# Gate product, transposes and up product in another order in each slot of an expert layer

## What was changed

TensorE makes the twelve gate matmuls, then the transposes of the slot in front, then the twelve up matmuls, and then the down product as before. A new semaphore tells ScalarE that the gate is done, and silu waits for that one; VectorE's multiply waits for silu and for up. The wait for the bank of up stands ahead of up.

```diff
@@ semaphores
-        s_gu, s_silu, s_a = sems("s_gu", "s_silu", "s_a")
+        s_gate, s_gu, s_silu, s_a = sems("s_gate", "s_gu", "s_silu", "s_a")
@@ scalar, slot
-                    a.wait_ge(s_gu, s.n + 1)
+                    a.wait_ge(s_gate, s.n + 1)
@@ vector, slot
                     v.wait_ge(s_silu, n)
+                    v.wait_ge(s_gu, n)
@@ tensor
-            def gate_up_high(s, e):
+            def product(w, dst, s, e):
+
+                for k in range(KD):
+                    for a_, wh in ((HI, HI), (HI, LO), (LO, HI)):
+                        mm = pe.matmul(dst[s.par][:, 0:s.width], ht[:, s.hpar, a_, k, :], weights(w, s, e, k, wh),
+                                       start=(k == 0 and a_ == wh), stop=(k == KD - 1 and a_ == LO))
+                return mm
+
+            def gate(s, e):
...
                 if s.c >= 2:
                     pe.wait_ge(s_silu, s.n - 1)
+                product(wg, p_g, s, e).then_inc(s_gate, 1)
+
+            def up(s, e):
+
+                if s.c >= 2:
                     pe.wait_ge(s_a, s.n - 1)
-                for k in range(KD):
-                    for wh in (HI, LO):
-                        for w, dst in ((wg, p_g), (wu, p_u)):
-                            pe.matmul(dst[s.par][:, 0:s.width], ht[:, s.hpar, HI, k, :], weights(w, s, e, k, wh),
-                                      start=(k == 0 and wh == HI), stop=False)
-
-            def gate_up_low(s, e):
-
-                for k in range(KD):
-                    for w, dst in ((wg, p_g), (wu, p_u)):
-                        mm = pe.matmul(dst[s.par][:, 0:s.width], ht[:, s.hpar, LO, k, :], weights(w, s, e, k, HI),
-                                       start=False, stop=(k == KD - 1))
-                mm.then_inc(s_gu, 1)
+                product(wu, p_u, s, e).then_inc(s_gu, 1)
@@ tensor, slot
                     if s.c:
-                        gate_up_high(s, e)
+                        gate(s, e)
...
                 if s and s.c:
-                    gate_up_low(s, e)
+                    up(s, e)
```

More of the change, by code:

```diff
@@ L1368, in _ @@
             pe.wait_ge(s_wfree, 6)
-            gate_up_high(Slot(0), None)
-            gate_up_low(Slot(0), None)
+            gate(Slot(0), None)
+            up(Slot(0), None)
             transpose_h(T - 1)
```

## The computation

```python
h = x @ W.T + (x @ A[idx].T) @ B[idx].T * s[idx]
shared = silu(h @ Ws_gate) * (h @ Ws_up) @ Ws_down
scores = softmax(h @ W_router); vals, ids = top_k(scores, 2)
he = silu(h @ We_gate[e]) * (h @ We_up[e])          # for each expert e
routed = sum over the two e of vals * (he @ We_down[e])
out = x + routed + shared
```

## Baseline

| | |
|---|---|
| time, median of 3 runs (lowest to highest) | 1040.58 us (1038.54 to 1043.68) |
| profiled execution, its own time and its span | 1036.55 us, 1034.8 us |
| TensorE matmul busy, share of the span | 1001.3 us, 97% |
| VectorE, ScalarE, GpSimd busy | 550.3, 552.5, 318.5 us |
| TensorE busy from 235 to 320 us | 81.75 of 85.00 us |
| TensorE busy from 320 to 430 us | 109.92 of 110.00 us |
| TensorE busy from 430 to 460 us | 29.25 of 30.00 us |
| TensorE busy from 460 to 900 us | 439.99 of 440.00 us |
| TensorE busy from 1000 us to the end | 29.09 of 34.80 us |

### One profiled run, no edit

The page is one execution under the profiler, slowest core; times in us unless marked ns, Lnnn a source line. Parts: engine busy times, 40 slices in busy tenths (PEclk is TensorE's granted clock), DMA queues, the critical chain, the costliest instruction groups (busy, mean ns, idle before and its releaser), DMA issues.

```text
span 1034.8 us, 22540 instructions
## 1 busy us (share of the span) xinstructions
PE 1001.3 (97%) x7451; PEld 617.9 (60%) x7452; DVE 550.3 (53%) x1448; ACT 552.5 (53%) x779; POOL 318.5 (31%) x422
## 2 busy tenths in 40 slices
PE   4999999899999999999999999999999999999997
PEld 3566666555565666666666666666666666665554
DVE  6888887377676666563333333333333333355544
ACT  4777777443565554445555555555555555433332
POOL 1010003000777510024444444444444444222000
PEclk8999999999999999999999999999999999999999
DMA  6576676614245533124444444444444444456211
GB/s 179 161 235 233 229 230 230 223 51 146 64 128 159 124 120 108 55 61 82 81 83 83 84 84 82 81 81 81 82 84 88 81 81 82 70 172 186 79 61 41
DMA packets 67034, 120.71 MB, mean 117 GB/s; under 512 B 13608, under 2 KB 23992, under 8 KB 66456
## 3 DMA queue, kind: packets, MB, share of 16 engines
q0 software_dynamic: 19216, 46.31, 23.4%
q1 hardware_dynamic: 47768, 73.70, 22.1%
HBM read 75.93 MB, written 52.71 MB: 124 GB/s over the span
## 4 chain that ended last, share of the span: by engine, by line
PE 75%; DVE 12%; DMA 6%; ACT 4%; issue 2%; SPq 1%; POOL 0%; ACTq 0%; DVEq 0%
PE ps L1300 26%; PE ps L1327 21%; PE ps L1307 14%; PE ps L1352 4%; PE ps L1188 4%; PE ps L1181 4%; DMA wu<-in_x_dram 3%; DMA wd<-in_L_ffn_We_down_dram 1%; DVE act L1136 1%; DMA ht_dram<-hturn 1%; ACT a L750 1%; DVE fsm L768 1%; PE ps L1246 1%; DVE wg L807 1%; DVE small L768 1%
## 5 line engine op out<-in xcount | busy, mean ns | idle before, releaser
L1300 PE MATMUL ps<-wu,ht 128*128 (+2 forms) x1080 | 324.1, 312 | 0.0
L1300 PE MATMUL ps<-wg,ht 128*128 (+2 forms) x1080 | 324.1, 313 | 0.0
L1327 PE MATMUL ps<-wd,at 128*128 128x512 f16 (+2 forms) x1183 | 277.7, 379 | 2.9 <-ACT at L737 2.9
L1136 DVE SCALAR_TENSOR_TENSOR act<-ps,cu,act 128x352 f32<-128x352 f32 (+2 forms) x135 | 78.8, 584 | 347.9 <-ACT act L744 347.8
L1327 PEld LDWEIGHTS ps<-wd,at 128*128 128x128 f16 (+1 forms) x1183 | 112.8, 98 | 129.1 <-issue 9.3
L750 ACT ACTIVATE a<-act,fsm 128x352 f16<-128x352 f32 (+2 forms) x135 | 78.9, 584 | 181.4 <-DVE fsm L784 181.4
L737 ACT ACTIVATE at<-ps 128x768 f16<-128x768 f16 x135 | 109.4, 810 | 115.3 <-PE ps L1352 115.0
L1307 PE MATMUL ps<-wu,ht 128*128 (+2 forms) x540 | 163.0, 313 | 0.0
L1307 PE MATMUL ps<-wg,ht 128*128 (+2 forms) x540 | 163.0, 312 | 0.0
L1300 PEld LDWEIGHTS ps<-wg,ht 128*128 128x128 f16 x1080 | 105.6, 98 | 56.0 <-issue 0.5
L1300 PEld LDWEIGHTS ps<-wu,ht 128*128 128x128 f16 x1080 | 105.7, 98 | 55.4
(11 more groups left out here) (198 smaller groups left out, 1083.4 us busy)
## 6 DMA issues: line engine op xcount, KB each, us to landing
wu<-in_x_dram SPq DMA_DIRECT2D x32, 256.0 KB, 4.4
h_dram<-h SPq DMA_DIRECT2D x32, 256.0 KB, 2.4
ht_dram<-hturn SPq DMA_DIRECT2D x32, 256.0 KB, 2.5
ht<-ht_dram SPq DMA_DIRECT2D x32, 256.0 KB, 3.5
acc<-in_x_dram SPq DMA_DIRECT2D x21, 256.0 KB, 2.8
sum_dram<-acc SPq DMA_DIRECT2D x21, 256.0 KB, 2.5
out_dram<-sum_dram POOLq DMA_DIRECT2D x21, 256.0 KB, 3.2
sum_dram<-in_x_dram POOLq DMA_DIRECT2D x12, 256.0 KB, 6.6
```

The lines of the kernel that those rows point to most:

```text
L1136: V.scalar_tensor_tensor(out=act[:, w_], in0=p_u[s.par][:, w_], scalar=col(cu, s.n), in1=act[:, w_], op0=ALU.mult, op1=ALU.mult).then_inc( ...
L1300: pe.matmul(dst[s.par][:, 0:s.width], ht[:, s.hpar, HI, k, :], weights(w, s, e, k, wh), start=(k == 0 and wh == HI), stop=False)
L1327: mm = pe.matmul(p_y[prev.par], at[0:rows, prev.par, a_, k, :], weights(wd, prev, e, k, b_)[0:rows], start=(m == 0), stop=(m == len(parts) ...
```

## Timing with the edit

The kernel needs nearly the same time, 0.39% less.

The changed kernel took 1034.74 us (median of 11 runs, 1032.09 to 1039.74) beside 1038.93 us for the kernel before, timed again with it (11 runs, 1037.42 to 1043.68). The ratio is 0.9961, with a 95% interval of 0.9944 to 0.9978: 0.39% less, 4.1 us, between 2.3 and 5.8.

A forecast was written before the change was run, and what follows sets the result against it. The prediction took TensorE to bound the kernel nearly everywhere behind the first slots. From 1040.6 us it took 0 for matmuls, 0 to 0.5 for transposes' waits and 1.5 to 2.5 for the down product: 1038.5 us, range 1035 to 1043.

The forecast's parts named there:

- The order costs no pitch: Gate and up matmuls on TensorE: twelve in a row into one PSUM bank cost the same per element, 0 us.
- Slack of the transposes stays near 1.0 us: Transposes waiting for the low half of a: chain and demand both move earlier, so 0 to -0.5 of 6.4 us.
- The down product waited 2.9 us for the copy: Before the down product: copy at gets 1.76 us of cover in place of 1.17, winning 1.5 to 2.5 us.
- 1040.6 less about 1.5 to 2.5 us: Whole kernel: the sum of the terms for matmuls, transposes' waits and down product, taken off the time before.
- Silu could be held up by a late copy: Slots with ScalarE late behind weight splits: strongest way to slower, 1048 us; slower by over 0.5% was given 0.07.
- 1038.5 us, 1035 to 1043: Whole kernel: forecast time and range; within 0.5% 0.84, faster by over 0.5% 0.09, slower by over 0.5% 0.07.

## Afterwards

### Why the prediction came out too small

**The cause of the measured gain.** Of the 4.1 us, about 3.4 are won in the 71 slots of routed experts, 0.048 us in each. Before, eight matmuls (8 x 149 ns = 1.19 us) lay between the transposes and the down product. That was too little cover: ScalarE's copy of the transposes to `at` ended too late for the first weight load of the down product to come early. In all 68 routed slots that were compared this load began at most 0.05 us ahead of its matmul; in the changed kernel it began 0.14 to 0.15 us ahead in all 68. In one slot of the kernel before, the transposes began at 711.26 and the copy ran to 712.60:

```profile
711.79 0.81 ACT L737 ACTIVATE at<-ps 128x768 f16<-128x768 f16 x1 [0.69 <-PE ps L1352]
...
712.83 0.25 PEld L1327 LDWEIGHTS ps<-wd,at 128*128 128x128 f16 x2 [0.24 <-issue]
```

The weight load came at 712.83, 0.23 us behind the end of the copy and together with its matmul; the last up matmul had begun at 712.63, so at the usual pitch the product would have begun at 712.78. Slots of this kind, with 0.05 us lost ahead of the product, take turns with slots in which the product begins on time and the loss, 0.05 us or less in most of them, stands behind it. In the slot in front the load led by 0.05 us, and the next work on TensorE came at 708.41, 1.99 us behind the start of the product, where 1.94 or 1.95 us is what the changed kernel takes:

```profile
706.37 1.66 PEld L1327 LDWEIGHTS ps<-wd,at 128*128 128x128 f16 x9
...
708.41 0.45 PEld L1188 LDWEIGHTS ps<-ident,route 128*128 128x128 f16 x8 [0.38 <-issue]
```

In the changed kernel a down product of the same stage has its copy done at 711.13 and reads

```profile
711.76 1.33 PEld L1329 LDWEIGHTS ps<-wd,at 128*128 128x128 f16 x7
```

0.15 us ahead of its matmul at 711.91, while the last up matmuls still ran. The Trainium skill, "TensorE: Matmul & The Clock Gate", section "Architectural detail: the array is 16× 32×32, not 1× 128×128", says that TensorE can pull weight loads ahead of matmuls in flight; this trace agrees, with the load at 711.76 and its matmul at 711.91, and the late copy took that lead away. A routed slot went from 6.349 to 6.301 us in two profiles of each kernel. Shortening the copy alone from 0.81 to 0.49 us (only its high half was copied), with the old order and the old silu, gave the same 6.301; giving back the old cover of eight matmuls with the early silu kept gave 6.354; delaying silu with the new cover left 6.301. So for the routed slots the cover is shown as the cause, and the early silu and the grouping are shown not to be.

**What the early silu does.** In the shared slots the two halves of the change work against each other, and nearly cancel. Beside 1037.19 us for the kernel before, the new order with silu still late took 1052.55 us. The early silu with the transposes left behind sixteen matmuls took 1032.96 us. Both together took 1033.16 us. So the time as a whole cannot be put down to the cover alone: the earlier transposes win 0.048 us in each routed slot and lose in the shared slots, and the early silu pays for that loss. Kept by itself, with the gate product first, it won as much as the whole change did.

**Point by point.**

- *The order costs no pitch: 0.* Right. Twelve matmuls in a row into one bank took 149 ns each, as the alternating ones had. The price of a down matmul that this was compared with, 221 ns, was read in a slot with a late weight load (1.99 us for nine, of which 0.05 us are the loss); without it they took 1.944 us, 216 ns each.
- *Slack of the transposes stays near 1.0 us, and nearly nothing of their 6.4 us of waits is won: 0 to -0.5 us.* Right in the routed slots (1.04 before, 0.97 after). Over all slots the waits did not fall but grew, to 8.4 and 7.4 us in two profiles.
- *The down product waited 2.9 us for the copy, most of which can go: -1.5 to -2.5 us.* This is the step that failed. The mechanism, more cover for the copy, is the right one; the term was sized from the wrong rows. The 2.9 us are three waits long enough to be listed for TensorE's matmuls. The first, 1.48 us at 213.65, stands behind other work of ScalarE in one of the first slots, and 0.6 us more cover took 0.5 us of it (0.98 us after). The second, 0.47 us at 317.07, stands behind a late load of weights; waits of that kind were 1.38 and 2.34 us in the first profile after, 1.06 and 0.27 us in the second. The third, 0.90 us at 1029.58, stands in the last slot, where no matmuls are left to cover the copy, and stayed 0.90. In all they were 5.6 and 3.2 us after the change, not less. What the cover did remove was not in those rows: 8.0 us of waits of the down product's weight loads and 11.9 us of those that follow them, from 460 to 900 us, with 0.048 us a slot behind them in the time. The term should have been 71 x 0.048 = 3.4 us.
- *1040.6 less about 1.5 to 2.5 us.* The three terms of the sum (0, 0 to 0.5, 1.5 to 2.5) add up to 1.5 to 3.0 us; the last 0.5 was left out.
- *Silu could be held up by a late copy, and 15 to 20 slots lose half a microsecond each.* It did not come about on that scale. Without the early silu the new order would have lost: with silu delayed behind up again, the kernel took 1052.55 us, a ratio of 1.0144.
- *1038.5 us, 1035 to 1043.* The kernel before came out at 1038.93 in the comparison and not at 1040.58, which accounts for 1.6 of the 3.8 us between forecast and result; the mis-sized term is the larger part of the rest. With 1038.93 as its base the same sum would have given some 1036.9; what the sum itself had wrong is the size of the gain, 4.1 us in place of 2.1.

**What hid it.** The windows had TensorE busy for 150.00 of 150.00 us, and I took that as proof that nothing was to be won but in the listed waits. The Trainium skill, "Perfetto Trace Analysis", section "Identifying the Most-Contended Engine", says that matmul busy time is no good measure of how near TensorE is to its limit, as its matmuls are pipelined. This trace agrees: busy time was 100% of the stage both with the 0.8% loss and without it. A count of the pieces at their undelayed pitches would have shown it: 24 x 0.149 + 0.335 (transposes) + 0.448 (transposes of rows) + 1.944 (down) = 6.30 us, against 6.35 in the timeline.

**What stays open.** The profiles account for 3 to 4 us, inside the interval of 2.3 to 5.8. Besides the 3.4 us, 18 of the intervals behind the routed stretch fell by some 1 us (104.64 and 105.27 before, 103.71 and 104.16 after), but the last two rose from 10.65 to 11.21. All 23 intervals there took 133.09 and 133.71 us before, 132.65 and 133.10 after. In the shared slots ahead of the routed stretch a regular pair took 11.64 us before and after, and six long intervals 42.5 us in place of 42.2. A finer split cannot be had from these profiles, since the stretch before the first transposes (201 to 206 us) and the first shared stretch (a late load of weights moved it by 4 us between two profiles of the changed kernel) vary more than what is sought. With ten matmuls behind the transposes in place of twelve, and the early silu, the kernel took 1030.28 us in four runs beside 1039.18 us, a ratio of 0.9897 to the kernel before (0.9860 to 0.9935). In its profile the same six intervals took 40.7 us and the 23 behind the routed stretch 131.87 us in place of 132.65, which is 2 to 3 us less than in the changed kernel; the rest is not accounted for.

### What to carry to other kernels

When TensorE is busy all the time, add up the pitches of one period and compare the sum with the period in the timeline, and read the waits of the weight loads beside those of the matmuls: a wait of under 0.1 us in front of a product is in no matmul row, but it comes back in every slot. A producer needs to be ready before the first weight load that reads it, not before the matmul, so cover is counted to there. Moving work across a dependent step shifts slack from one wait to another: here two of the four moved matmuls (fourteen ahead of the transposes) were enough to cover the copy, and the other two only brought the transposes closer to the chain that feeds them. A change with two halves is best run with each half alone, for here one half by itself lost 15 us and the other won as much as both.

### What the runs showed of the hardware

A weight load that waits starts some time after what it waits for. From the end of ScalarE's copy to the first weight load of the down product 0.13 or 0.14 us passed in 35 of the 68 routed slots of the kernel before, and 0.22 or 0.23 us in the 33 that lie between them. With more cover the load did not wait, and began 0.63 us behind the end of the copy.

A single wait cost more than its length. Behind the wait of 2.34 us at 369.56 in the first profile of the changed kernel, the nine down matmuls took 3.58 us until the next gate matmul, where they took 1.94 elsewhere. The granted clock by windows (from:to, length, then busy us of TensorE, weight loads, VectorE, ScalarE and GpSimd with counts, then granted clock, DMA share, GB/s):

```profile
355.00:365.00 10.00, 10.00 (x66) 5.96 (x64) 7.10 (x17) 4.27 (x7) 3.17 (x1) 1.00 0.81 155
...
370.00:372.00 2.00, 2.00 (x6) 0.72 (x5) 1.59 (x6) 0.49 (x2) 0.98 (x1) 0.50 0.80 201
...
374.00:376.00 2.00, 2.00 (x18) 1.35 (x17) 1.81 (x2) 0.38 (x1) 0.00 (x0) 1.00 0.01 4
```

From 370 to 372 us TensorE ran at the lower of its two levels, 0.50 or 1.2 GHz, and by 374 us it was back at 2.4 GHz: 1.64 us on top of the wait. With the transposes behind fourteen matmuls a wait of 2.7 us for the same copy (350 to 352.7 us) was followed by a granted clock of 0.58 from 352.7 to 356 us and a down product longer by 1.3 us. A wait of 1.56 us for the copy, with the transposes behind sixteen matmuls, was followed by a down product of the usual length (1.95 us), and so was the wait of 1.38 us at 320.50 in the first profile of the changed kernel.
